# A four-layer graph network on one core: two layers' edge sums kept in PSUM, fed by exact bf16 pieces

**Profiler page.** The page is one execution under the profiler, slowest core; times in us unless marked ns, Lnnn a source line. Parts: engine busy times, 40 slices in busy tenths (PEclk is TensorE's granted clock), DMA queues, the critical chain, the costliest instruction groups (busy, mean ns, idle before and its releaser), DMA issues.

```text
span 8768.2 us, 139505 instructions
## 1 busy us (share of the span) xinstructions
PE 5523.5 (63%) x26542; PEld 5178.2 (59%) x26543; DVE 3667.0 (42%) x11172; ACT 1324.2 (15%) x3990; POOL 6287.6 (72%) x6499
## 2 busy tenths in 40 slices
PE   6888888888444444444368988889984333333333
PEld 5888888887433333333368888888884333333333
DVE  5444444545544444444443333333333333333233
ACT  2222222222100000000022222222222000000000
POOL 4777777776377777777747777777754777777776
PEclk7555555555555555555556676666665555555555
DMA  2222222222011111111112222222211111111111
GB/s 65 65 65 65 65 64 65 65 65 58 20 25 25 25 25 25 25 25 25 25 31 40 39 40 39 39 39 39 40 29 21 26 26 26 26 26 26 26 26 30
DMA packets 482198, 333.29 MB, mean 38 GB/s; under 512 B 368642, under 2 KB 376581, under 8 KB 480547
## 3 DMA queue, kind: packets, MB, share of 16 engines
q0 software_dynamic: 207680, 266.88, 14.3%
q1 hardware_dynamic: 274499, 66.20, 3.7%
HBM read 322.91 MB, written 36.84 MB: 41 GB/s over the span
## 4 chain that ended last, share of the span: by engine, by line
PE 26%; DMA 23%; issue 20%; DVE 14%; POOL 8%; DVEq 7%; ACT 1%; ACTq 0%; POOLq 0%; SPq 0%
PE ps L393 19%; DMA gat<-rows,idx 13%; DMA gat<-kv_rows,idx 10%; POOL gat L316 8%; DVE oh L335 4%; DVEq L364 4%; DVE acc L364 4%; DVEq L353 2%; PE ps L409 2%; PE ps L264 2%; PE ps L421 1%; DVE prod L1193 1%; DVE prod L342 1%; PE ps L891 1%; PE ps L872 1%
## 5 line engine op out<-in xcount | busy, mean ns | idle before, releaser
L316 POOL DMA_INDIRECT gat<-rows,idx x4848 | 4720.9, 974 | 1847.1 <-issue 1283.2
L393 PE MATMUL ps<-gat,oh 128*128 128x64 f32 x6464 | 1573.4, 425 | 2551.1 <-issue 939.0
L393 PEld LDWEIGHTS ps<-gat,oh 128*128 128x128 f32 x6464 | 1439.1, 328 | 2664.6 <-issue 960.2
L364 DVE TENSOR_TENSOR acc<-acc,ps 128x64 f32 (+1 forms) x6488 | 1420.4, 222 | 2637.1 <-PE ps L393 1327.3
L316 POOL DMA_INDIRECT gat<-kv_rows,idx x1616 | 1537.9, 952 | 518.9 <-issue 451.4
L421 PEld LDWEIGHTS ps<-q,oht 128*128 128x128 f32 x6464 | 1388.0, 304 | 58.7 <-issue 1.3
L421 PE MATMUL ps<-q,oht 128*128 x6464 | 1373.7, 385 | 0.9 <-ACT oht L725 0.9
L393 PEld LDWEIGHTS ps<-msg,oh 128*128 128x128 f32 x6480 | 1350.9, 307 | 3.6 <-DVE msg L1088 2.7
L393 PE MATMUL ps<-msg,oh 128*128 128x69 f32 (+1 forms) x6480 | 1344.1, 380 | 3.3 <-DVE msg L1088 2.5
L335 DVE TENSOR_TENSOR oh<-iota,dloc 128x512 f32<-128x512 f32 x1620 | 1121.2, 692 | 174.3 <-issue 143.5
L409 PE MATMUL ps<-ident,oh 128*128 128x128 f32 x3240 | 823.9, 404 | 393.4 <-DVE oh L335 391.0
(11 more groups left out here) (201 smaller groups left out, 2377.2 us busy)
## 6 DMA issues: line engine op xcount, KB each, us to landing
gat<-rows,idx POOLq DMA_INDIRECT x4848, 2.4
att<-attr_s SPq DMA_DIRECT2D x1620, 16.0 KB
gat<-kv_rows,idx POOLq DMA_INDIRECT x1616, 2.5
attr_s<-in_edge_attr SPq DMA_DIRECT2D x100, 250.0 KB
kv_rows<-stage SPq DMA_DIRECT2D x1, 1792.0 KB, 8.1
rows<-stage SPq DMA_DIRECT2D x2, 896.0 KB, 5.6
kv_rows<-stage SPq DMA_DIRECT2D x1, 1344.0 KB, 6.5
rows<-stage SPq DMA_DIRECT2D x2, 672.0 KB, 4.6
```

The lines of the kernel that those rows point to most:

```text
L316: nc.gpsimd.indirect_dma_start(gat[:, k, u, 0:width], None, table, bass.IndirectOffsetOnAxis(ap=idx[:, k, u:u + 1], axis=0)).then_inc(s["l ...
L364: ins = nc.vector.tensor_tensor(a, a, ps[:, 4 + bank, u * width:(u + 1) * width], ALU.add)
L393: mm = nc.tensor.matmul(ps[:, 4 + k % 2, u * width:(u + 1) * width], oh[:, k, u, :], rhs(u), start=True, stop=True)
```

**Old kernel.**

| what | value |
|---|---|
| median of 3 runs | 8779.17 us (8776.15 to 8788.5) |
| span of the profiled execution | 8768.2 us |
| POOL busy | 6287.6 us, 72% |
| PE busy | 5523.5 us, 63% |
| PEld busy (weight loads, beside PE) | 5178.2 us, 59% |
| DVE busy | 3667.0 us, 42% |
| ACT busy | 1324.2 us, 15% |
| mean DMA rate | 38 GB/s |

**Task.**

```python
# layer 1                                   # layer 3
norm = deg_inv_sqrt[src] * deg_inv_sqrt[dst]   h = embeddings * (out_deg ** (-0.5))[:, None]
msg = xw[src] * norm[:, None]                  agg = jax.ops.segment_sum(h[src], dst, num_segments=n_nodes)
out = jax.ops.segment_sum(msg, dst, ...) + b   return agg * (in_deg ** (-0.5))[:, None]
return jax.nn.relu(out)
```

**Patch.** Only layers 1 and 3 change. The table of rows is stored as three bf16 pieces per number (rounded value, rounded rest, rounded rest of that), 192 bf16 per node, 384 bytes in place of 256. The one-hot is bf16, built by four comparisons per group, each of one bf16 row 0..127 with one scalar per partition, in place of one float32 comparison of 512 columns. TensorE multiplies it by each of the three pieces in turn, and adds straight into the tile's 64 columns in PSUM, where the sums of all 49 tiles stay for the whole layer (seven banks). The additions by VectorE, the four partial sums with their zeroing, and the adding up at the end are gone; a layer begins and ends with seven products by zero over those banks. The one-hots of `olo` and `ohi` in layer 1 are built as before. ScalarE and VectorE split the table into the pieces ahead of its store.

```diff
@@ edge_pool: rows of 192 bf16 in layers 1 and 3
-                            gat[:, k, u, 0:width], None, table,
+                            to[:, k, u, 0:width], None, table,
...
-            edge_pool(pool, 1, rows[0], D, "agg")
+            edge_pool(pool, 1, rows[0], PIECES * D, "agg")
...
-            edge_pool(pool, 3, rows[2], D, "agg")
+            edge_pool(pool, 3, rows[2], PIECES * D, "agg")
@@ one_hot
+            if n in (0, 2):
+                ins = nc.vector.tensor_tensor(
+                    oh[:, kk, :, :], iota[:, :].unsqueeze(1).to_broadcast([P, U, P]),
+                    dloc[:, bass.ds(at, U)].unsqueeze(2).to_broadcast([P, U, P]), ALU.is_equal)
+            else:
+                for u in range(U):
+                    ins = nc.vector.tensor_scalar(ohp[:, kk, u, :], iotab[:, :], dloc[:, bass.ds(at + u, 1)], None, ALU.is_equal)
@@ new functions
+        def whole_sums(pe, n, first):
+
+            for b in range(SUM_BANKS):
+                mm = nc.tensor.matmul(ps[:, b, :], zerob[:, :], zero16, start=first, stop=not first, skip_group_check=True)
+            mm.then_inc(L[n]["agg"] if first else L[n]["done"], R if first else 1)
+
+        def add_rows(pe, n, i, k):
+
+            places = load_tiles(pe, i * R + k)
+            pe.wait_ge(L[n]["oh"], i * R + k + 1)
+            pe.wait_ge(L[n]["land"][k], (i + 1) * 16 * U)
+            for u in range(U):
+                to = sums_at[:, bass.ds(places[u] * D, D)]
+                for m in range(PIECES):
+                    mm = nc.tensor.matmul(to, ohp[:, k, u, :], gatp[:, k, u, m * D:(m + 1) * D], start=False, stop=False,
+                                          skip_group_check=True)
+            return mm
+
+        def split_act(act, n, of, left):
+
+            for to, source in ((0, of), (1, left)):
+                for part in range(2):
+                    act.wait_ge(s_whole, (n // 2) * 4 + to * 2 + part + 1)
+                    t = PART_TILES[part]
+                    nc.scalar.copy(split[n][:, t, to * D:(to + 1) * D], source[:, t, :]).then_inc(s_part, 1)
+
+        def split_dve(dve, n, of, left):
+
+            base = (n // 2) * 4
+            for part in range(2):
+                t = PART_TILES[part]
+                dve.wait_ge(s_part, base + part + 1)
+                nc.vector.tensor_tensor(left[:, t, :], of[:, t, :], split[n][:, t, 0:D], ALU.subtract).then_inc(s_whole, 1)
+            for part in range(2):
+                t = PART_TILES[part]
+                dve.wait_ge(s_part, base + 2 + part + 1)
+                nc.vector.tensor_tensor(split[n][:, t, 2 * D:3 * D], left[:, t, :], split[n][:, t, D:2 * D],
+                                        ALU.subtract).then_inc(s_stage, 1)
@@ TensorE, layer 1 (layer 3 alike, without the count)
-            zero_sums(pe, 1, 1, D)
+            whole_sums(pe, 1, True)
             with pe.Fori(0, ROUNDS) as i:
                 for k in range(R):
-                    pe.wait_ge(s["oh"], i * R + k + 1)
-                    pe.wait_ge(s["land"][k], (i + 1) * 16 * U)
-                    mm = sum_edges(pe, 1, i * R + k, k, D, lambda u: gat[:, k, u, 0:D])
+                    add_rows(pe, 1, i, k)
...
+            whole_sums(pe, 1, False)
@@ VectorE, layer 3 (layer 1 alike, with the one-hots of the count)
+            split_dve(dve, 3, h, h)
             s = L[3]
-            one_hot(dve, 3, 0, 0)
-            dve.wait_ge(s["acc"], 1)
             with dve.Fori(0, ROUNDS) as i:
                 for k in range(R):
-                    dve.wait_ge(s["agg"], i * R + k + 2)
-                    one_hot(dve, 3, i, k + 1)
-                    places = load_tiles(dve, i * R + k - 1)
-                    accumulate(dve, 3, i * R + k, k, 1, places, D)
-            last_sums(3, 1, D)
-            for part in range(2):
-                a0, t0 = edge_sums(part, D), cut(tmp1, part)
+                    dve.wait_ge(s["agg"], i * R + k + 1)
+                    one_hot(dve, 3, i, k)
+            dve.wait_ge(s["done"], 1)
+            for part in range(2):
+                a0, t0 = cut(summed, part), cut(tmp1, part)
```

More of the change, by code:

```diff
@@ L48 @@
 SCALE = float(D) ** -0.5
+PIECES = 3
 CLIP = 5.0 / SCALE
@@ L76, in build_gnn @@
         kv_rows = dram("kv_rows", [NPAD, 2 * D])
-        rows = [dram(f"rows{n}", [NPAD, D]) for n in range(3)]
+        rows = [dram("rows0", [NPAD, PIECES * D], BF16), dram("rows1", [NPAD, D]), dram("rows2", [NPAD, PIECES * D], BF16)]
         counts = dram("counts", [NPAD + P])
@@ L83, in build_gnn @@
         h = sb("h", [P, TILES, D])
-        q = sb("q", [P, TILES, D])
-        y = sb("y", [P, TILES, D])
+        qy = sb("qy", [P, 2, TILES, D])
+        q, y = qy[:, 0], qy[:, 1]
         stage = sb("stage", [P, 2, TILES * D])
@@ L108, in build_gnn @@
         attT = sb("attT", [P, 2, P])
+        flat = acc[:, :, :].rearrange("p u n -> p (u n)")
+        pieces_at = lambda a: a.bitcast(BF16)[:, 0:TILES * PIECES * D].rearrange("p (t c) -> p t c", c=PIECES * D)
+        split = {1: pieces_at(flat), 3: pieces_at(qy[:, :, :, :].rearrange("p a t d -> p (a t d)"))}
+        gatp = gat[:, :, :, :].rearrange("p k u d -> p (k u d)").bitcast(BF16).rearrange("p (k u d) -> p k u d", k=R, u=U)
+        ohp = oh[:, :, :, :].rearrange("p k u n -> p (k u n)").bitcast(BF16)[:, 0:R * U * P].rearrange("p (k u n) -> p k u n", k=R, u=U)
         olo = oht[:, :, :, :].rearrange("p a u n -> p (a u n)").bitcast(BF16).rearrange("p (k u n) -> p k u n", k=R, u=U)
@@ L121, in build_gnn @@
         zerob = sb("zerob", [P, P], BF16)
+        iotab = sb("iotab", [P, P], BF16)
         ones = sb("ones", [1, P])
@@ L131, in build_gnn @@
         CW = CHUNKS
-        flat = acc[:, :, :].rearrange("p u n -> p (u n)")
         WIN = LAG + P
@@ L165, in build_gnn @@
         ps = ctx.enter_context(nc.psum_tensor("ps", [P, 8, 512], F32))
+        sums_at = ps[:, :, :].rearrange("p b n -> p (b n)")
+        SUM_BANKS = -(-TILES * D // 512)
+        HIST = SUM_BANKS
+        assert 512 % D == 0 and HIST < 8
+        zero16 = zeros[:, :].bitcast(BF16)[:, 0:512]
         s_order, s_fell, s_fellt, s_flag = sem("order_loaded"), sem("falls_found"), sem("falls_turned"), sem("order_known")
@@ L182, in build_gnn @@
         s_bcs = sem("broadcast_rows_copied")
-        s_half, s_free = sem("half_of_sums_zeroed"), sem("gates_used")
+        s_half = sem("half_of_sums_zeroed")
         s_cidx = sem("chunk_numbers_ready")
@@ L194, in build_gnn @@
         s_hist = sem("sources_counted")
+        s_whole, s_part = sem("rows_to_split"), sem("rows_rounded")
         s_fin, s_out = sem("result_ready"), sem("result_stored")
@@ L200, in build_gnn @@
               for n in range(NPROD)]
-        sums = dict(idx="indices", oh="onehot", agg="summed", acc="accumulated")
+        taken = dict(idx="indices", oh="onehot", agg="summed")
+        sums = taken | dict(acc="accumulated")
+        whole = taken | dict(done="sums_closed")
         turned = dict(t="onehot_turned", oht="turned_copied", qe="dst_rows", exp="act", used="rows_used", clip="before_act")
@@ L204, in build_gnn @@
         L = [dict({key: sem(f"l{n}_{name}") for key, name in names.items()}, land=[sem(f"l{n}_landed{k}") for k in range(R)])
-             for n, names in enumerate((sums | turned | attention, sums, sums | turned, sums))]
+             for n, names in enumerate((sums | turned | attention, whole, sums | turned, whole))]
         s_att = [sem(f"attr_landed{k}") for k in range(R)]
@@ L306, in edge_pool @@
         def edge_pool(pool, n, table, width, free):
-            s = L[n]
+            s, to = L[n], gat if n in (0, 2) else gatp
             with pool.Fori(0, ROUNDS) as i:
@@ L334, in one_hot @@
             at = (i * R + k) * U
-            ins = nc.vector.tensor_tensor(
-                oh[:, kk, :, :], iota[:, :].unsqueeze(1).to_broadcast([P, U, P]),
-                dloc[:, bass.ds(at, U)].unsqueeze(2).to_broadcast([P, U, P]), ALU.is_equal)
+            if n in (0, 2):
[5 more added lines that the diff above has]
+                    ins = nc.vector.tensor_scalar(ohp[:, kk, u, :], iotab[:, :], dloc[:, bass.ds(at + u, 1)], None, ALU.is_equal)
             if extra:
@@ L622, in _ @@
                 sp.wait_ge(s_stage, part + 1)
-                store_rows(rows[0], y, part)
+                store_rows(rows[0], split[1], part)
             for part, (_, end) in enumerate(PARTS):
@@ L646, in _ @@
                 sp.wait_ge(s_stage, part + 3)
-                store_rows(rows[2], staged, part)
+                store_rows(rows[2], split[3], part)
             cut = PART_TILES[1].start
@@ L745, in _ @@
             first_indices(act, 1)
+            split_act(act, 1, y, q)
             with act.Fori(0, ROUNDS) as i:
@@ L788, in _ @@
             tanhs(1)
-            act.wait_ge(s_free, 1)
-            zero_acc_act(act, slice(0, U // 2), D)
             root(1)
-            zero_acc_act(act, slice(U // 2, U), D).then_inc(L[3]["acc"], 1)
             first_indices(act, 3)
```

(61 more changed lines are left out.)

**Effect.** New time over old: 1.0171, so slower.

The changed kernel took 8935.28 us (median of four runs, 8909.53 to 8950.46) against 8783.44 us before: 1.0171 times as long, 95% interval 1.0159 to 1.0183. It is slower by about 152 us. The profiled execution was the fastest of the four (8909.53 us).

What follows compares the result with a forecast made beforehand. The prediction took GpSimd's gathers to bound layers 1 and 3, at about 4040 us together. With -40 us in layer 3, -35 us in layer 1 and edges cancelling, 8779 - 75 = 8704 us, between 8635 and 8785 us.

Steps and rivals of the forecast that it cites:

- GpSimd's gathers pace layers 1 and 3: Layers 1 and 3: 1616 gathers each at 1.25 us, a floor of about 4040 us that the change does not touch.
- The excess over that floor: Gather time above 1.25 us, read as VectorE holding GpSimd up: about 95 us in layer 1, 45 us in layer 3.
- the gather of 1.30 us: A gather starting under the float32 comparison, said to last until about when that ended; one under PSUM additions took 0.95 us.
- I count -35 us: Layer 1: the count's two comparisons stay, which gathers they hit depends on the phase; -35 us of about 95 us excess.
- The way to the slower side: Layer 1: float32 comparisons hold one gather 0.5 us in every group, 200 us for 95, kernel near 8845 us; slower 0.12.
- -40 us in layer 3: Layer 3: the 0.69 us comparison becomes four short ones, so most of the 45 us excess goes.
- The split ahead of each layer and the additions gone at its end cancel: Layers' edges: some 8 us of subtractions and a larger store, against about 11 us of additions less some 3 us of products.

**Why the prediction was wrong.**

The forecast was 8704 us, a gain of 75 us; the kernel took 8935.28 us, a loss of 152 us. The main cause: in layer 1 the two float32 comparisons for the source count (a low one of 512 columns, a high one of 196 right behind it), which now follow four scalar ones, hold a gather of GpSimd, which sets the pace, in four groups of five. Between 2400 and 4300 us 263 gathers were held 0.87 us each, 228 of 1900 us; before the change 397 were held 0.22 us each, 86 us. With all comparisons of layer 1 made scalar the kernel took 8641.9 us.

With the float32 comparisons left in, two things were each enough to take the loss away. One is their place in time. When two further scalar comparisons per group, whose result nothing reads, were added, so that the float32 ones came 0.33 us later, layer 1 fell from 2288.6 to 2029.1 us and the kernel from 8935 to 8654 us; with the same instructions in another order (the low comparison moved ahead of the scalar ones, which changes both its place and what runs ahead of it) the kernel took 8644.7 us. The other is the four scalar comparisons ahead of them. With one float32 comparison of 512 columns put back in their place, the gathers still met the count's comparisons at nearly the same place, but were held 0.12 us on average, and the kernel took 8678.5 us.

Point by point:

- **GpSimd's gathers pace layers 1 and 3, at no less than 1.25 us each, and wider rows cost nothing there: right.** With 384-byte rows layer 3 ran 1120 gathers in 1400 us, 1.25 us each.
- **The excess over that floor is VectorE holding GpSimd: right.** With the count's comparisons also made scalar, no float32 comparison was left in layer 1, and it took 2023.0 us; before the change it took 2111.9 us. One row was misread on the way: the gather of 1.30 us did not end about when the comparison did, but 0.82 us after it (8699.89 and 8699.07); it was the hold of 0.36 us that ended with the comparison.
- **"In layer 1 the two comparisons of the count stay; which gathers they hit depends on the phase, and I count -35 us": this step failed.** Measured was +177 us. The step took 35 of the 95 us of hold away and had no term for a change of place or of length. Part of the change of place can be worked out from a stretch of layer 1 before the change:

```profile
2999.74 1.97 PE L393 MATMUL ps<-gat,oh 128*128 128x64 f32 x8 [3.20 <-DMA gat<-rows,idx]
...
3002.11 1.11 DVE L364 TENSOR_TENSOR acc<-acc,ps 128x64 f32 x4 [2.62 <-PE ps L872]
3003.14 0.69 DVE L335 TENSOR_TENSOR oh<-iota,dloc 128x512 f32<-128x512 f32 x1
3003.49 1.17 POOL L316 DMA_INDIRECT gat<-rows,idx  x1 [0.30 <-issue]
3003.75 0.68 DVE L339 TENSOR_TENSOR oht<-iota,slo 128x512 bf16<-128x512 f32 x1
```

There the low comparison (L339) began 4.01 us after TensorE started on the landed rows (2999.74 to 3003.75), with 1.97 us of products and 1.11 us of additions between. The changed kernel has 1.32 us of bf16 products and no additions, and the low comparison begins 2.29 us after (3003.75 to 3006.04). It moved by 1.72 us against gathers that come every 1.25 us, so it meets them at another place. The length could not be read there: the gather at 3003.49 was held 0.23 us, to the end of the one comparison that it met, and none between 2400 and 4300 us longer than 0.53 us.

- **The way to the slower side was named, with the remaining float32 comparisons holding a gather 0.5 us in every group, and 8845 us: right in kind, too small, and the slower side was given a chance of 0.12.** The hold was 0.87 us, because a gather caught under the low comparison waited for the high one too. Counted in four groups of five (263 in the 335 groups of 1900 us at four times 1.418 us), this alone is 0.87 x 263 / 335 x 404 = 276 us of hold in the layer, in place of the 200 that was priced and of the 95 counted for the kernel before.
- **-40 us in layer 3: right in size (-43.1 us), wrong in reason.** The forecast gave it to the four short scalar comparisons in place of one float32 comparison. With the one wide float32 comparison put back, layer 3 kept its pace (1122 gathers in 1400 us, 1120 with the scalar ones), and none of these gathers met the comparison, where 169 of 1096 had met it before the change. There the place in time is enough to free the gathers.
- **The split ahead of each layer and the additions gone at its end cancel: right, within what the traces tell.** +10.9 and +5.1 us at the starts, -9.7 and -8.4 us at the ends. The step before layer 3 varies, though: from the last gather of layer 2 to the first of layer 3 it was 160.7 us in the changed kernel, and 160.4 to 172.5 us in six variants with the same code there.

Two things stay open. Placed almost alike, a caught gather waits for the whole run of float32 comparisons when scalar ones stand at the head of the run (0.87 us for two, 0.98 us for three), but only for the one it meets, or not at all, when a float32 comparison heads the run or follows additions, as before the change: with one wide comparison in place of the four scalar ones the mean hold was 0.12 us and the kernel took 8678.5 us. So the scalar comparisons have a part in the loss beside the shift in time, though gathers that meet them alone are hardly held (0.001 us on average). Making the last scalar comparison a float32 one did not bring the short hold back (9012 us), so it is not the instruction right ahead that decides; what does was not found. And that the hold is at a port of SBUF is argued from what is held and when, not shown by itself.

**What to carry to other kernels.**

When one engine paces a loop in steady rhythm, a change to other engines moves their instructions against that rhythm even where it frees them. Before calling freed time harmless, lay the timeline of one round side by side with the shortened chain, and look at which instruction of the pacing engine the contending one now meets. Where gathers are issued by GpSimd, prefer comparisons with one SBUF tensor and a scalar, and for all of them (8641.9 us here; scalar ones ahead of float32 ones were the slow arrangement), or order the two-input ones so that no gather begins just before or under them: in this kernel the order alone was worth 290 us of 8935.

**What the runs showed of the hardware.**

- Adding two instructions per group to an engine that was not the bottleneck made the kernel 281 us faster (8935 to 8654 us), and reordering three groups of instructions 290 us (8935 to 8645 us).
- A software gather that takes 0.94 us was stretched to 1.72 us by a float32 comparison of 512 columns that began 0.06 us before it, and not at all by one that began 0.15 us after it. By the Trainium skill, page "SBUF — State Buffer", section "SBUF: two separate sides", the one that starts first has the shared ports for the whole instruction. The trace differs in two ways: the gather that began first was still held when the comparison came within 0.11 us, and the hold reached to the end of two or three instructions (0.87 and 0.98 us).
- What ran ahead of the comparisons changed the hold. Behind scalar comparisons a caught gather waited 0.87 us, for the whole run; with one float32 comparison in their place the mean was 0.12 us, and a gather that began 0.04 us after the low comparison waited 0.53 us, for that one alone.
- Scalar comparisons of bf16 with one SBUF tensor, four in 0.74 us, let gathers through: 75 gathers under them took 0.001 us longer on average.
